# The last stage of a perceiver block: self-attention, gate and feed-forward in another order over four pairs of sequences, with the last addition on another engine

### What is the reference?

```python
# second block, after the layer norm and the product with W_qkv
q8, k8, v8 = act_quant(q), act_quant(k), act_quant(v)        # float8_e4m3fn, one scale per tensor
attn = softmax((q8 @ k8^T) * (q_scale * k_scale) / sqrt(16))  # 16 heads of 16 channels
x = x + concat(attn @ v8 * v_scale) @ W_out + b_out
# third block
x1 = layernorm(x)
gating = softmax(x1 @ W_gate.T)                 # 16 gates for each latent
indicator = one_hot(argmax(gating)); top1_val = max(gating)
q, k, v = split(x1 @ W_qkv.T)
k_shared = sum_h indicator * k                  # the head that the gate chose
v_shared = sum_h indicator * top1_val * v
y = softmax(causal(q @ k_shared^T / sqrt(16))) @ v_shared
x = x + y
```

### What was edited?

The operations become small functions, and one step calls them for four pairs: p0, p1, p2 and p3. Compared with before:

- On PE the transposes of the quantised queries and keys are issued at the end of the step before, between the transposes of the attention's output and its projection. The gate's selected values are duplicated one step later.
- On ACT the feed-forward's exponential comes in the next step, after the first key blocks. Scaling for the quantiser comes before the attention's exponential, and the copies of the transposed probabilities come between the feed-forward's operations.
- On DVE the four quantising operations stand between those of the gate. The gate's sum, its inverse and the selected values come in the next step. The layer norm's statistics are taken at the end of a step, its moments and the rest in the next.
- The weighting waits for both transposed copies at once. The turned keys have a semaphore of their own (`kT`).
- The last addition, of `y` and the latents, goes from DVE to POOL.

The operations that are computed and their shapes are the same. The core of the diff follows; the small functions that it doesn't show hold the instructions of the old step unchanged, under new names.

```diff
 def weigh_pe(nc, pe, S, i, out, pT, vbd):
 
     pe.wait_ge(S.vbd, at(i, 1, 1))
+    pe.wait_ge(S.pTe, at(i, NC, NC))
     for l in range(HS // 2):
         m = head_pair(l)
-        if l % 4 == 0:
-            pe.wait_ge(S.pTe, at(i, NC, l // 4 + 1))
         for b in range(2):
             last = nc.tensor.matmul(out[b * SQ:(b + 1) * SQ, m * VB:(m + 1) * VB],
                                     pT[:, l, b * SQ:(b + 1) * SQ], vbd(b, m), start=True, stop=True)
     last.then_inc(S.pv, 1)
 
 
-def transposed_act(nc, act, S, i, dst, src):
-    for c in range(NC):
-        act.wait_ge(S.pT, at(i, NC, c + 1))
-        nc.scalar.activation(dst[:, 4 * c:4 * c + 4, :].rearrange("p m n -> p (m n)"), src[:, c, :], ACT.Copy).then_inc(S.pTe, 1)
-
-
-def softmax_dve(nc, dve, S, i, scores, shifted, st):
+def transposed_act(nc, act, S, i, c, dst, src):
+    act.wait_ge(S.pT, at(i, NC, c + 1))
+    nc.scalar.activation(dst[:, 4 * c:4 * c + 4, :].rearrange("p m n -> p (m n)"), src[:, c, :], ACT.Copy).then_inc(S.pTe, 1)
+
+
+def maxima_dve(nc, dve, S, i, scores, st):
 
     dve.wait_ge(S.smm, at(i, 1, 1))
     nc.vector.tensor_reduce(st[:, 0, :], scores.rearrange("p (h k) -> p h k", k=SQ), AX.X, ALU.max).then_inc(S.smax, 1)
+
+
+def shift_dve(nc, dve, S, i, scores, shifted, st):
+
     dve.wait_ge(S.smax, at(i, 1, 1))
     dve.wait_ge(S.pT, at(i, NC, 0))
     nc.vector.tensor_tensor(shifted.rearrange("p (h k) -> p h k", k=SQ), scores.rearrange("p (h k) -> p h k", k=SQ),
                             over(st[:, 0, :], SQ), ALU.subtract).then_inc(S.sub, 1)
 
 
-def values_and_inverse_dve(nc, dve, S, i, pv, st):
...
+def inverse_dve(nc, dve, S, i, pv, st):
 
     pv = pv.rearrange("p (m j) -> p m j", j=VB)
     dve.wait_ge(S.pv, at(i, 1, 1))
     nc.vector.reciprocal(st[:, 1, :].rearrange("p (m h) -> p m h", h=2), pv[:, :, 2 * DS:VB]).then_inc(S.inv, 1)
...
-            step(None, None, None, 0)
-            step(0, None, None, 1)
-            step(1, 0, None, 2)
+            step(0, None, None, None)
+            step(1, 0, None, None)
+            step(2, 1, 0, None)
             with eng.Fori(0, NPAIR - 3) as i:
-                step(i + 2, i + 1, i, i + 3)
-            step(NPAIR - 1, NPAIR - 2, NPAIR - 3, None)
-            step(None, NPAIR - 1, NPAIR - 2, None)
-            step(None, None, NPAIR - 1, None)
+                step(i + 3, i + 2, i + 1, i)
+            step(None, NPAIR - 1, NPAIR - 2, NPAIR - 3)
+            step(None, None, NPAIR - 1, NPAIR - 2)
+            step(None, None, None, NPAIR - 1)
...
+            def turn_quantised(a):
+                pe.wait_ge(A.q8, at(a, 1, 1))
+                pe.wait_ge(A.oTe, at(a, 1, 0))
+                for n in range(2 * NC):
+                    last = nc.tensor.transpose(bf[:, n * P:(n + 1) * P], r8[:, n * P:(n + 1) * P], T.identb[:, :])
+                last.then_inc(A.T, 1)
...
+            def attention_scores(a):
+                pe.wait_ge(A.qT, at(a, 1, 1))
+                pe.wait_ge(A.kbd, at(a, 1, 1))
+                pe.wait_ge(AS.pTe, at(a, NC, 0))
+                scores_pe(nc, pe, AS, W.passed, att_scores, q8T, lambda c: k8bd[:, c, :, :])
...
+            def turn_queries(f):
+                pe.wait_ge(G.q, at(f, 1, 1))
+                pe.wait_ge(G.gsub, at(f, 1, 1))
+                for n in range(NC):
+                    last = nc.tensor.transpose(ffn_T[:, n * P:(n + 1) * P], q2[:, n * P:(n + 1) * P], T.ident[:, :])
+                last.then_inc(G.T, 1)
...
+            def turn_keys(f):
+                pe.wait_ge(G.krep, at(f, 1, 1))
+                pe.wait_ge(G.qT, at(f, 1, 1))
+                nc.tensor.transpose(ffn_T[:, NC * P:(NC + 1) * P], krep[:, :, :].rearrange("p h d -> p (h d)"), T.ident[:, :]).then_inc(G.kT, 1)
...
+            def feed_scores(f):
+                pe.wait_ge(G.krep, at(f, 1, 1))
+                alone(pe, W.passed)
+                for r in range(2):
+                    rows = slice(r * ROW, (r + 1) * ROW)
+                    for b in range(2):
+                        nc.tensor.matmul(ffn_scores[b * SQ:(b + 1) * SQ, r, :], T.identb[rows, rows],
+                                         maskb[rows, :].unsqueeze(1).broadcast_to([SQ, HH, SQ]), start=True, stop=False)
+                pe.wait_ge(G.kbd, at(f, 1, 1))
+                scores_pe(nc, pe, GS, W.passed, ffn_scores, q2T, lambda c: k2bd[:, :, :], False)
...
+            def step(p0, p1, p2, p3):
+                if p1 is not None:
+                    duplicate_values(p1)
+                if p3 is not None:
+                    transpose_pe(nc, pe, T, GS, p3, ffn_scores, prob2)
+                if p1 is not None:
+                    attention_scores(p1)
+                if p2 is not None:
+                    turn_normed(p2)
+                if p3 is not None:
+                    duplicate_selected(p3)
+                if p2 is not None:
+                    gates_and_heads(p2)
+                if p1 is not None:
+                    transpose_pe(nc, pe, T, AS, p1, att_scores, prob)
+                if p2 is not None:
+                    turn_queries(p2)
+                if p3 is not None:
+                    weigh_pe(nc, pe, GS, p3, ffn_pv, pT2, lambda b, m: vbd2[:, b, :])
+                if p2 is not None:
+                    turn_keys(p2)
+                if p1 is not None:
+                    weigh_pe(nc, pe, AS, p1, att_pv, pT, lambda b, m: vbd[:, b, m, :])
+                if p2 is not None:
+                    feed_scores(p2)
+                if p1 is not None:
+                    turn_output(p1)
+                if p0 is not None:
+                    turn_quantised(p0)
+                if p1 is not None:
+                    project_output(p1)
...
+            def step(p0, p1, p2, p3):
+                if p1 is not None:
+                    key_blocks(p1)
+                if p3 is not None:
+                    feed_exp(p3)
+                if p2 is not None:
+                    inverse_root_guess(nc, act, L, p2, lx[:, 1, :], lx[:, 2, :], lx[:, 0, :])
+                if p1 is not None:
+                    queries_turned(p1)
+                if p3 is not None:
+                    transposed_act(nc, act, GS, p3, 0, pT2, ffn_scores)
+                if p2 is not None:
+                    normed_turned(p2)
+                if p3 is not None:
+                    transposed_act(nc, act, GS, p3, 1, pT2, ffn_scores)
+                if p0 is not None:
+                    scaled(p0)
+                if p1 is not None:
+                    value_blocks(p1)
+                    attention_exp(p1)
+                if p2 is not None:
+                    feed_queries(p2)
+                if p1 is not None:
+                    transposed_act(nc, act, AS, p1, 1, pT, att_scores)
+                if p2 is not None:
+                    feed_queries_turned(p2)
+                if p1 is not None:
+                    transposed_act(nc, act, AS, p1, 0, pT, att_scores)
+                if p2 is not None:
+                    feed_key_blocks(p2)
+                if p1 is not None:
+                    output_turned(p1)
+                if p2 is not None:
+                    gate_exp(p2)
...
+            def quantised(a):
+                dve.wait_ge(A.sum, at(a, 1, 1))
+                dve.wait_ge(A.dup, at(a, 1, 0))
...
+            def statistics(f):
+                dve.wait_ge(A.x3, at(f, 1, 1))
+                alone(dve, W.passed)
+                nc.vector.bn_stats(stats[:, :], latents(f)).then_inc(G.stats, 1)
...
+            def feed_output(f):
+                dve.wait_ge(GS.inv, at(f, 1, 1))
+                dve.wait_ge(stored, 16 * f)
+                nc.vector.tensor_tensor(y[:, :].rearrange("p (m h d) -> p m h d", h=2, d=DS), values_of(ffn_pv),
+                                        over(st2[:, 1, :].rearrange("p (m h) -> p m h", h=2), DS), ALU.mult).then_inc(G.y, 1)
...
+            def step(p0, p1, p2, p3):
+                if p2 is not None:
+                    moments(p2)
+                if p3 is not None:
+                    gate_inverse(p3)
+                    selected_value(p3)
+                if p2 is not None:
+                    normed(p2)
+                if p1 is not None:
+                    maxima_dve(nc, dve, AS, p1, att_flat, st)
+                if p3 is not None:
+                    feed_values(p3)
+                if p1 is not None:
+                    shift_dve(nc, dve, AS, p1, att_flat, prob[:, :], st)
+                if p2 is not None:
+                    gate_max(p2)
+                if p0 is not None:
+                    exponents(p0)
+                if p2 is not None:
+                    gate_candidates(p2)
+                if p0 is not None:
+                    magic(p0)
+                if p2 is not None:
+                    gate_first(p2)
+                    gate_shifted(p2)
+                    gate_indicator(p2)
+                if p0 is not None:
+                    rounded(p0)
```

(167 more changed lines are left out.)

107 lines of the change are left out of this document (12 added, 95 removed).

### What did one profiled run look like?

One profiled execution on the slowest core, in us unless ns is written; L12 is line 12 of the kernel. 1 busy time (PEld: TensorE's weight loads), 2 busy tenths in 40 slices (PEclk: granted clock), 3 DMA queues, 4 the chain that ended last, 5 costly groups with the idle time before them and its releaser, 6 DMA issues. The chain is left out here.

```text
span 1631.8 us, 29308 instructions
## 1 busy us (share of the span) xinstructions
PE 1478.4 (91%) x6176; PEld 997.1 (61%) x6176; DVE 1308.6 (80%) x2125; ACT 1161.7 (71%) x4831; POOL 942.0 (58%) x1474
## 2 busy tenths in 40 slices
PE   5997999999999999999999999999999697466766
PEld 4664666666666666666666666666666475344444
DVE  6787889888998988899898889989898566445564
ACT  5886788878787877878887888888887553334442
POOL 4003778878887887888788787878787400000000
PEclk9998999999999999999999999999999898668778
DMA  3000000000000000000000000000000200000000
GB/s 135 28 1 1 1 21 1 21 2 21 7 15 22 1 21 2 21 9 13 22 1 21 2 21 10 11 22 1 21 1 22 86 0 0 1 0 7 6 3 11
DMA packets 9817, 25.04 MB, mean 15 GB/s; under 512 B 736, under 2 KB 6144, under 8 KB 9520
## 3 DMA queue, kind: packets, MB, share of 16 engines
q1 hardware_dynamic: 9648, 23.49, 3.9%
HBM read 22.44 MB, written 1.05 MB: 14 GB/s over the span
## 5 line engine op out<-in xcount | busy, mean ns | idle before, releaser
L710 PE MATMUL psK<-wkh,c_cTh 128*124 128x512 f32 x832 | 509.9, 613 | 6.1 <-DVE c_prod L901 3.7
L901 DVE TENSOR_TENSOR c_prod<-psK,c_c 124x512 f32<-124x512 f32 x624 | 427.6, 685 | 65.8 <-PE psK L710 62.3
L1060 POOL TENSOR_TENSOR c_acc<-c_acc,c_prob 123x1024 f32<-123x1024 f32 (+1 forms) x192 | 459.2, 2392 | 0.6 <-ACT c_prob L803 0.4
L730 PE MATMUL psO<-c_prob,raw 123*128 123x512 f32 (+1 forms) x832 | 424.8, 591 | 0.0
L710 PE MATMUL psK<-wkl,c_cTh 128*124 128x512 f32 x832 | 329.1, 396 | 0.0
L918 DVE TENSOR_TENSOR c_prob<-psS,c_ss 124x512 f32<-124x512 f32 x416 | 287.1, 690 | 51.7 <-PE psS L721 34.0
L797 ACT ACTIVATE c_unused<-c_prod 124x128 f32<-124x128 f32 x832 | 247.5, 299 | 112.0 <-DVE c_prod L901 112.0
L803 ACT ACTIVATE c_prob<-c_prob,shift 124x1024 f32<-124x1024 f32 x208 | 239.0, 1149 | 59.4 <-DVE c_prob L918 48.7
L908 DVE TENSOR_REDUCE c_ss<-c_prod 124x8 f32<-124x1024 f32 x208 | 253.8, 1220 | 7.2
L789 ACT ACTIVATE c_unused<-psK 124x128 f32<-124x128 f32 x832 | 218.8, 277 | 52.9 <-PE psK L710 37.1
L710 PEld LDWEIGHTS psK<-wkh,c_cTh 128*124 128x124 f32 x832 | 154.6, 186 | 143.6 <-issue 88.6
(11 more groups left out here) (306 smaller groups left out, 2397.5 us busy)
## 6 DMA issues: line engine op xcount, KB each, us to landing
raw<-in_ctx SPq DMA_DIRECT2D x16, 799.5 KB
raw<-in_L_xattn_Wq SPq DMA_DIRECT2D x3, 512.0 KB, 9.4
xs<-in_x SPq DMA_DIRECT2D x1, 1024.0 KB, 5.8
big<-in_L_xattn_Wk SPq DMA_DIRECT2D x1, 1024.0 KB, 8.7
qkv<-in_L_xattn_Wo SPq DMA_DIRECT2D x1, 1024.0 KB, 6.1
out<-s_y SPq DMA_DIRECT2D x8, 128.0 KB, 1.7
raw<-in_L_xattn_Wv SPq DMA_DIRECT2D x1, 832.0 KB, 4.4
big<-in_L_ffn_W_qkv SPq DMA_DIRECT2D x1, 768.0 KB, 12.6
```

The lines of the kernel that those rows point to most:

```text
L710: last = nc.tensor.matmul(psK[0:ROWS, c % 2, :], x[:, slot, :], w[:, cols], start=(n == 0), stop=(n == len(terms) - 1))
L730: nc.tensor.matmul(psO[:, half, :], raw[0:rows, b, tile, :], prob[0:rows, probs(v), half * BANK:(half + 1) * BANK], start=(tile == 0), sto ...
L901: nc.vector.tensor_tensor(prod[:, k % 2, c - GRAM, :].rearrange("p (h c) -> p h c", c=CD), psK[0:ROWS, c % 2, :].rearrange("p (h c) -> p h ...
L1060: nc.gpsimd.tensor_tensor(acc[0:rows, batch % 2, :], acc[0:rows, batch % 2, :], prob[0:rows, probs(s), :], ALU.add).then_inc(S.acc, 1)
```

### How long did it take before?

| | |
|---|---|
| time, median of 3 runs | 1632.03 us (1631.08 to 1635.18) |
| time of the profiled execution | 1633.5 us |
| its span in the profile | 1631.8 us |
| start of the last stage's first instruction | 1404.40 us |
| busy in the whole span: PE, DVE, ACT, POOL | 91%, 80%, 71%, 58% |
| mean granted TensorE clock | 0.95 of full speed |

### What did the forecast say?

It took a ring of handoffs between in-order queues to bound the step. Seven steps of 6.0 us gave 42, the second step 3, the two last perhaps 1: 46 us off, so 1586 us, range 1573 to 1601.

### What happened to the run time?

Change in run time: -4.0%.

The changed kernel takes 1566.74 us (median of four runs, 1563.28 to 1569.34), against 1631.55 us before (four runs, 1630.24 to 1635.18): a ratio of 0.9598, with a 95% interval of 0.9573 to 0.9623.

A forecast was written before the change was run, and what follows sets the result against it.

The forecast's parts named there:

- the ring: Self-attention loop: handoffs between in-order queues, from one residual addition to the next, bind the step of 25.7 us.
- 6.0 were forecast: Each loop step: 7.0 us of waits removed less about 1.0 given back, leaving a step of 19.7 us.
- The stage is bound by a ring of handoffs and no engine is full: Loop step from 1482 to 1507 us: PE busy 15.93 of 25.00 us, DVE 15.07, ACT 11.15; handoffs bind it.
- The output no longer waits behind the quantising, 2.9 us: Attention's output on DVE: its wait behind the next pair's quantising goes, about 2.9 us a step.
- The copies of the transposed probabilities ahead of the key blocks, 2.3 us: ACT, ahead of the attention's weighting: copies put before the key blocks take 2.3 of 4.4 us off a step.
- The norm no longer waits behind copies and value blocks on ACT, 1.8 us: ACT, from variance to logarithm: the wait behind copies and value blocks goes, 1.8 us a step.
- Given back, 1.0 us: Between attention's output and projection: four transposes and the feed-forward's scores now stand there, adding about 1.0 us a step.
- The products themselves, no term: Head products and projection on PE: the forecast's sum held no term for a change in their durations.
- The steps outside the loop, 16 us in all: Steps before and after the loop give 6.0 us each, the second step 3, the two last perhaps 1.
- The addition on GpSimd costs some tenths at the very end: Last addition, moved to GpSimd: slower by some tenths, off the ring except at the very end.
- The way to a slower time, a new ring over two steps: ACT and PE queues: finer interleaving closes it, 7.0 us come back plus 1, giving 1640 us; chance of slower 0.03.
- the three read as 7.0 us: Waits in the loop step at attention's output, weighting and norm: 2.9, 2.3 and 1.8 us, together 7.0.

### Why was the prediction right in direction and too small in size?

**The main cause.** The change makes the loop's step 15.4 us long instead of 25.7, and the loop's five steps are 51.5 of the 70.4 us between the profiled executions. Two causes act together. The first is the order: with the old order's pauses on PE filled by useless products, the step was 23.05 us where the granted clock stayed at 1.00; the new order's, at the same clock, is 15.42. So 7.6 us a step are the waits taken out of the ring, where 6.0 were forecast. The second is TensorE's clock: filling the pauses alone, with nothing else changed, took the step from 25.7 to 23.05 us and the kernel from 1633.41 to 1614.66 us. So 2.65 us a step are the clock's, where nothing was forecast. These two numbers rest on two of that run's five steps. In a third at a clock of 1.00 the step was 22.5 us, which would give 7.1 and 3.2 us, and in the other two the clock fell, so that the mean of the five was 23.3 us. The new order ran all five steps at 1.00, and its longest pause on PE was 0.8 us; the 7.6 and the 2.65 us together are the 10.3 that the step lost.

The ring is the loop of handoffs from one residual addition, behind the attention's projection, to the next. In pieces, by the starts and ends in the timelines, in us:

| piece of the step | before, two steps | old order, pauses filled | after |
|---|---|---|---|
| residual addition to transposes of the normed latents | 5.3, 5.6 | 6.0 | 3.2 |
| from there to the end of the probabilities' transposes | 6.8, 8.3 | 5.2 | 5.4 |
| from there to the start of the attention's weighting | 4.3, 4.2 | 4.5 | 1.8 |
| from there to the start of the attention's output | 4.4, 4.4 | 4.4 | 1.5 |
| from there to the residual addition | 3.9, 3.7 | 2.9 | 3.6 |
| sum | 24.7, 26.2 | 23.05 | 15.4 |
| granted clock of PE | 0.85, 0.76 | 1.00 | 1.00 |

**Point by point.**

- *The stage is bound by a ring of handoffs and no engine is full*: right. PE was busy for at most 18 of 26 us, and a reordering with the same operations took 40% off the step.
- *The output no longer waits behind the quantising, 2.9 us*: right, 4.4 us became 1.5. Moved alone in the old order, the quantising took 3.1 us off the step and the kernel to 1613.0 us.
- *The copies of the transposed probabilities ahead of the key blocks, 2.3 us*: close. The piece fell from 4.3 to 1.8, 2.5 us, and by 2.7 us at an equal clock. Putting the copies back in the new order cost 2.1 us a step at an equal clock.
- *The norm no longer waits behind copies and value blocks on ACT, 1.8 us*: a little small. The piece fell by 2.1 and 2.4 us from the two steps before, and by 2.8 us at an equal clock. Undone in the new order, this part cost 4.3 us a step, an unmeasured share of it the clock's.
- *Given back, 1.0 us, since transposes and scores stand between the output and the projection*: wrong as part of the sum. At an equal clock they cost 0.7 us (2.9 to 3.6), but before, the projection ran at the low clock (2.07 us, after 1.08), so the piece got no longer at all (3.7 to 3.9 before, 3.6 after).
- *The products themselves, no term*: this is the step that failed. The gate's and heads' products and the transposes behind them took 6.8 and 8.3 us in alternate steps, and take 5.4 now. The sum left their durations, and the projection's, as they were in the profile of before, where PE ran them wholly or for the greater part at half its clock: eight head products in 4.5 and 5.5 us and a projection in 2.07, which take 2.85 and 1.08 us now. The granted clock of 0.83 over the step stood in the stretch that the prediction read, and was not used. This piece fell by 2.1 us on the mean of the two steps of before. The piece with the projection fell by 0.25 where 1.0 was to be added. The norm, the copies and the output together fell by 0.7 us more than forecast. So 6.0 becomes 10.05, which is the mean of those two steps (25.5) less 15.4. The order was undersized too. At an equal clock (the old order with filled pauses against the new one) the norm gave 1.0 us more than forecast and the copies 0.45 more, and 0.3 less was given back; with 0.2 lost on the products, the forecast 6.0 becomes the 7.6 above.
- *The steps outside the loop, 16 us in all (two of 6.0, 3 and 1)*: near, 18.0.
- *The addition on GpSimd costs some tenths at the very end*: as forecast. From the start of the last multiplication to the store's issue it is 1.50 us, where it was 1.06. In the loop it is off the ring. The addition takes 722 ns on GpSimd and took 424 on VectorE, 1.7 times as long. The Trainium skill's page "GPSIMD Engine Reference", section "Elementwise — side-by-side cycle accounting", has the same addition 1.96 times slower on GpSimd at 2048 elements a partition; the trace agrees in direction, and at 256 elements shows 1.7.
- *The way to a slower time, a new ring over two steps, closed by the feed-forward's exponential at the head of ACT's next step*: it didn't come about. In the step from 1475.67 to 1491.09 us the exponential starts 0.15 us behind its subtraction's end, and no pause of PE in the loop exceeds 0.8 us.

**The clock, as the runs show it.** Before, the clock was 0.50 (1.2 GHz) in the stretch behind PE's pause of 3.83 us, back at 1.00 (2.4 GHz) some microseconds of work later, and 0.50 again in the products behind the pause of 2.43 us. In the new order with the attention's copies put late, it fell from 1.00 to 0.50 within a pause of 2.2 us and stayed there for the following 8 us, and the step was 20.5 us. Filled with sixteen small products the same order ran at 1.00, in 17.5 us, and the kernel took 1582.5 instead of 1597.2 us. The Trainium skill's page "TensorE: Matmul & The Clock Gate", section "Part 1: The HAM clock gate", says that the clock has two levels, 1.2 and 2.4 GHz, and goes by how busy PE has been recently. The traces here agree: the granted clock takes these two levels, and both runs with filled pauses raised it with nothing else changed. The length of one pause doesn't settle it, though. In the old order with filled pauses the clock fell to 0.50 in two of five steps behind a pause of 0.86 us, which stood in the other three as well. What made the difference stays open.

**What stays open.** The clock's share of the ten microseconds is 2.65 us by the old order (2.4 by the mean of its five filled steps, 3.2 by the shortest). In the new order with late copies the clock cost 2.9 us. A run of the finished new order at a low clock would need a pause of its own and wasn't made. The addition put back on VectorE wasn't tried either. The order's part is not a plain sum of its three pieces: undone one at a time in the new order they cost 1.1 (the quantising in one piece, clock 1.00), 5.0 (the copies, 2.9 of it the clock) and 4.3 us a step (the norm, at a mean clock of 0.83 to 0.91).

### What carries over to other kernels?

When a stage is bound by handoffs, cut its ring at one operation that comes once a step and price each piece between; waits behind foreign work in an in-order queue could be added up here, as the three read as 7.0 us gave 7.7. Then look at the granted clock of the stretch before any duration of PE is carried into the sum: where it is under 1.00, the rows hold products at half speed, and a change that closes PE's pauses can shorten them as well. A short run with useless products in the pauses can measure that share before the reordering is written; read it from the steps whose clock stays at 1.00, which here were three of five.

### What did the runs show of the hardware that was not expected?

- In the loops each pause of PE of 2.2 to 2.6 us, and each of 3.8 us, in steps of 19 to 26 us, came with a granted clock that fell to 0.50 in it or behind it, for some 3 to 10 us. In the changed kernel pauses of up to 0.8 us, and with the quantising in one piece of up to 1.1 us, left it at 1.00 in every step. But in the filled old order it fell in two of five steps behind a pause of 0.86 us, so that no safe length can be read from these runs.
- Extra products made the kernel faster twice: 44 in a step of the old order took 18.8 us off the whole, and 16 in a step of the new order with late copies 14.7 us.
- The eight head products, four with 512 columns and then four with 256, took 2.85 us in a stretch at 1.00 and 5.47 in one at 0.50.
